# A one-hot sort on TensorE: float32 parts by subtraction, or bytes summed in a bank of their own

### What does this kernel compute?

```python
row = edge_index[0]
agg = jax.ops.segment_sum(edge_attr, row, num_segments=node_feats.shape[0])   # 6250 nodes
node_in = jnp.concatenate([node_feats, agg], axis=1)
h = node_in @ W1 + b1
out = h @ W2 + b2
...
x = _layernorm(x + out, axis=-1)
```

### What was edited?

The upper 16 bits of a value still go as bf16, with the node's number, into sums of their own (`upper`). The two lower bytes are read as unsigned whole numbers: ScalarE turns byte 1, times 256, and VectorE byte 0 into bf16, and both are summed in the second PSUM bank of the group (`lower`). ScalarE copies the upper sums as bf16 into the upper halves of the row buffer, and the lower sums as 16-bit whole numbers into the lower halves, in three copies for one. The fourth chunk of the upper sums lies in one bank that both groups in flight share (`p_last`, the bank that held the marks before); its copy comes first and releases it. The marks move into banks that are shared with others, with waits for that. GpSimd clears the row buffers once at the start.

```diff
-        rest1 = sb("rest1", [P, SORTS, T, D], f32)
-        low = sb("low", [P, SORTS, T, D], bf16)
+        byte0 = sb("byte0", [P, SORTS, T, D], bf16)
+        byte1 = sb("byte1", [P, SORTS, T, D], bf16)
...
+        def upper(g, k):
+            return p_last[:, g % 2 * DW:(g % 2 + 1) * DW] if k == C - 1 else p_sort[g % 2][:, k * DW:(k + 1) * DW]
+
+        def lower(g, k):
+            return p_sort[g % 2][:, 512 + k * D:512 + (k + 1) * D]
+
+
+        def p_mark(s):
+            return p_rank if s else p_y
...
+            nc.gpsimd.memset(rows[:, :, :], 0.0).then_inc(rows_cleared, 1)
             pool.wait_ge(hot_counted, NB)
...
+            def take_byte1(g):
+                if g == Y - 1:
+                    act.wait_ge(rest_loaded, DMA)
+                else:
+                    i = load_of(g)
+                    act.wait_ge(data_loaded[i % LSLOTS], DMA * (i // LSLOTS + 1))
+                if g >= SORTS:
+                    act.wait_ge(sorted_, g - SORTS + 1)
+                nc.scalar.activation(byte1[:, g % SORTS, :, :], tile_of(g)[:, :, 0:D].bitcast(u8)[:, :, 1::4], ACT.Copy,
+                                     scale=256.0).then_inc(byte1_ready, 1)
...
+                if g + 2 < Y:
+                    take_byte1(g + 2)
                 act.wait_ge(sorted_, g + 1)
                 if g >= RSLOTS:
                     act.wait_ge(*landed_before(g))
-                nc.scalar.copy(rows[:, g % RSLOTS, :].rearrange("p (h c) -> p h c", c=HALF),
-                               p_sort[g % 2][:, :].rearrange("p (h c) -> p h c", c=512)[:, :, 0:HALF]
+                to = rows[:, g % RSLOTS, :]
+                nc.scalar.copy(to[:, (C - 1) * DW:RW].bitcast(bf16)[:, 1::2], upper(g, C - 1)).then_inc(last_taken, 1)
+                nc.scalar.copy(to[:, 0:(C - 1) * DW].bitcast(bf16)[:, 1::2], p_sort[g % 2][:, 0:(C - 1) * DW])
+                nc.scalar.copy(to.rearrange("p (k c) -> p k c", c=DW)[:, :, 0:D].bitcast(u16)[:, :, 0::2],
+                               p_sort[g % 2][:, 512:512 + C * D].rearrange("p (k c) -> p k c", c=D)
                                ).then_inc(rows_ready, 1)
...
-                tile = tile_of(g)
-                high = tile[:, :, 0:D].bitcast(bf16)[:, :, 1::2]
-                nc.vector.tensor_tensor(rest1[:, g % SORTS, :, :], tile[:, :, 0:D], high, ALU.subtract
-                                        ).then_inc(rest_ready, 1)
-
-            def split_2(g):
-                dve.wait_ge(rest_ready, g + 1)
-                mid = rest1[:, g % SORTS, :, :].bitcast(bf16)[:, :, 1::2]
-                nc.vector.tensor_tensor(low[:, g % SORTS, :, :], rest1[:, g % SORTS, :, :], mid, ALU.subtract
-                                        ).then_inc(split_ready, 1)
+
+            def take_byte0(g):
+                nc.vector.tensor_copy(byte0[:, g % SORTS, :, :], tile_of(g)[:, :, 0:D].bitcast(u8)[:, :, 0::4]
+                                      ).then_inc(byte0_ready, 1)
...
-                split_1(g)
+                begin_group(g)
                 make_place(g)
-                split_2(g)
+                take_byte0(g)
...
             def mark(g):
                 pe.wait_ge(step_ready, g + 1)
+                s = g // BATCH
                 if g % BATCH == 0 and g:
-                    pe.wait_ge(both_ready, 2 * (g // BATCH))
-                nc.tensor.matmul(p_mark[:, g % BATCH * 2:(g % BATCH + 1) * 2], lhsT=step[:, g % 4, :],
+                    pe.wait_ge(ranks_ready, sum(len(parts_of(r)) for r in range(s)))
+                nc.tensor.matmul(p_mark(s)[:, g % BATCH * 2:(g % BATCH + 1) * 2], lhsT=step[:, g % 4, :],
                                  rhs=marks[:, g, :], start=True, stop=True).then_inc(marked, 1)
...
+                if c == 0 and s:
+                    pe.wait_ge(both_ready, 2 * s + 2)
...
-                pe.wait_ge(split_ready, g + 1)
+                pe.wait_ge(byte1_ready, g + 1)
+                pe.wait_ge(byte0_ready, g + 1)
                 tile = tile_of(g)
                 for k in range(C):
-                    at = k // 2 * 512 + k % 2 * DW
-                    to = p_sort[g % 2][:, at:at + DW]
+                    if k == C - 1 and g:
+                        pe.wait_ge(last_taken, g)
                     for t in range(T):
                         lhsT = place[:, g % SORTS, t, k * P:(k + 1) * P]
-                        nc.tensor.matmul(to, lhsT=lhsT, rhs=tile[:, t, :].bitcast(bf16)[:, 1::2],
+                        nc.tensor.matmul(upper(g, k), lhsT=lhsT, rhs=tile[:, t, :].bitcast(bf16)[:, 1::2],
+                                         start=(t == 0), stop=(t == T - 1))
+                        nc.tensor.matmul(lower(g, k), lhsT=lhsT, rhs=byte1[:, g % SORTS, t, :],
                                          start=(t == 0), stop=False)
-                        nc.tensor.matmul(to[:, 0:D], lhsT=lhsT, rhs=rest1[:, g % SORTS, t, :].bitcast(bf16)[:, 1::2],
-                                         start=False, stop=False)
-                        last = nc.tensor.matmul(to[:, 0:D], lhsT=lhsT, rhs=low[:, g % SORTS, t, :],
+                        last = nc.tensor.matmul(lower(g, k), lhsT=lhsT, rhs=byte0[:, g % SORTS, t, :],
                                                 start=False, stop=(t == T - 1))
                 last.then_inc(sorted_, 1)
```

More of the change, by code:

```diff
@@ L7, in bass_segment_sum_resnorm_kernel @@
     f32, i32, bf16, f16 = mybir.dt.float32, mybir.dt.int32, mybir.dt.bfloat16, mybir.dt.float16
-    u16 = mybir.dt.uint16
+    u16, u8 = mybir.dt.uint16, mybir.dt.uint8
     ALU = mybir.AluOpType
@@ L36, in bass_segment_sum_resnorm_kernel @@
     RW = C * DW
-    HALF = RW // 2
     Y = 324
@@ L270, in bass_segment_sum_resnorm_kernel @@
         p_raw = pb("p_raw")
-        p_mark = pb("p_mark")
+        p_last = pb("p_last")
         p_y = pb("p_y")
@@ L352, in bass_segment_sum_resnorm_kernel @@
         key_ready = sem("key_ready")
-        rest_ready = sem("rest_ready")
-        split_ready = sem("split_ready")
+        byte0_ready = sem("byte0_ready")
+        byte1_ready = sem("byte1_ready")
+        rows_cleared = sem("rows_cleared")
+        last_taken = sem("last_taken")
         sorted_ = sem("sorted")
@@ L617, in _ @@
                 make_step(g)
+            act.wait_ge(rows_cleared, 1)
+            take_byte1(0)
+            take_byte1(1)
             count = 0
@@ L771, in _ @@
             dve.wait_ge(raw_total_done, 1)
-            nc.vector.tensor_copy(total_c, p_mark[0:NB, 16:18]).then_inc(table_step, 1)
+            nc.vector.tensor_copy(total_c, p_last[0:NB, 16:18]).then_inc(table_step, 1)
             dve.wait_ge(table_step, 5)
@@ L799, in _ @@
             dve.wait_ge(begin_done, 1)
-            nc.vector.tensor_copy(begin, p_mark[0:NB, SEGS:SEGS + 1])
-            nc.vector.tensor_copy(first_k[:, :], p_mark[0:NB, 0:SEGS])
-            nc.vector.tensor_copy(totals[:, :], p_mark[0:NB, 32:32 + SEGS]).then_inc(table_step, 1)
+            nc.vector.tensor_copy(begin, p_last[0:NB, SEGS:SEGS + 1])
+            nc.vector.tensor_copy(first_k[:, :], p_last[0:NB, 0:SEGS])
+            nc.vector.tensor_copy(totals[:, :], p_last[0:NB, 32:32 + SEGS]).then_inc(table_step, 1)
             dve.wait_ge(table_step, 12)
@@ L891, in place_rows @@
                 dve.wait_ge(marked, s * BATCH + n)
-                halves = p_mark[:, 0:2 * n].rearrange("p (g h) -> p g h", h=2)
+                halves = p_mark(s)[:, 0:2 * n].rearrange("p (g h) -> p g h", h=2)
                 nc.vector.tensor_scalar(both[:, 0:n], halves[:, :, 0], row_2[:, :], None, ALU.add).then_inc(both_ready, 1)
@@ L958, in _, with begin_group @@
             finish_slots(0, 0, 0)
-            def split_1(g):
+            def begin_group(g):
                 if g == Y - 1:
@@ L1123, in _ @@
             for k in range(2):
-                last = nc.tensor.matmul(p_mark[0:NB, 16 + k:17 + k], lhsT=raw_cnt16[:, k, :], rhs=before[:, P:P + 1],
+                last = nc.tensor.matmul(p_last[0:NB, 16 + k:17 + k], lhsT=raw_cnt16[:, k, :], rhs=before[:, P:P + 1],
                                         start=True, stop=True)
@@ L1147, in _ @@
             pe.wait_ge(whole_ready, 1)
-            nc.tensor.matmul(p_mark[0:NB, 0:SEGS + 1], lhsT=before[0:NB, 0:NB], rhs=wide16[:, :], start=True, stop=True)
-            nc.tensor.matmul(p_mark[0:NB, 32:32 + SEGS], lhsT=before[0:NB, P:P + NB], rhs=wide16[:, 0:SEGS],
+            nc.tensor.matmul(p_last[0:NB, 0:SEGS + 1], lhsT=before[0:NB, 0:NB], rhs=wide16[:, :], start=True, stop=True)
+            nc.tensor.matmul(p_last[0:NB, 32:32 + SEGS], lhsT=before[0:NB, P:P + NB], rhs=wide16[:, 0:SEGS],
                              start=True, stop=True).then_inc(begin_done, 1)
@@ L1254, in _ @@
                     if n == 0:
+                        pe.wait_ge(both_ready, 2)
                         pe.wait_ge(x_loaded, 2 * DMA)
```

### What does the profiler show before the change?

How to read it: one execution, slowest core, us unless ns; L and a number is a source line. 1 busy time by engine, 2 the same in 40 slices (tenths; PEclk the granted TensorE clock), 3 DMA queues, 4 the chain that set the end, 5 groups by cost and what they waited for, 6 DMA issues and landing times.

```text
span 1707.1 us, 48519 instructions
## 1 busy us (share of the span) xinstructions
PE 1508.0 (88%) x16835; PEld 1377.9 (81%) x16835; DVE 1453.9 (85%) x3895; ACT 432.1 (25%) x1278; POOL 1062.2 (62%) x1013
## 2 busy tenths in 40 slices
PE   7368889879899899889979989989987999969997
PEld 3157778778789889789979978979987888869996
DVE  7499789799999799789979969979875888859997
ACT  7513334333223223223223322322111000000005
POOL 1212667767777777777777777777777777750000
PEclk9558999999999999899989999999998999989999
DMA  9653456668778788778878878878877999968882
GB/s 325 232 206 103 141 173 190 197 191 258 249 246 272 248 265 271 240 231 267 261 241 256 261 233 278 266 253 258 262 240 218 314 320 318 317 201 230 231 233 85
DMA packets 348006, 408.85 MB, mean 239 GB/s; under 512 B 30099, under 2 KB 237074, under 8 KB 347634
## 3 DMA queue, kind: packets, MB, share of 16 engines
q1 hardware_dynamic: 278966, 259.49, 51.1%
q0 software_dynamic: 48144, 133.61, 21.1%
q10 hardware_dynamic: 20652, 12.64, 2.5%
HBM read 252.47 MB, written 153.16 MB: 238 GB/s over the span
## 4 chain that ended last, share of the span: by engine, by line
PE 34%; POOL 31%; issue 13%; DVE 11%; ACT 5%; DMA 4%; DVEq 1%; SPq 0%; POOLq 0%; ACTq 0%
POOL bounce L533 23%; POOL bounce L543 8%; PE p_sort L1214 8%; PE p_sort L1232 6%; PE p_sort L1234 5%; PE p_sort L1236 5%; DMA bounce<-rows,row_at 4%; PE p_raw L1214 3%; PE p_y L1214 3%; ACT arena L605 2%; ACT pool_w L589 2%; DVE place L983 2%; DVE raw_scan L943 2%; PE p_rank L1178 1%; DVE low L976 1%
## 5 line engine op out<-in xcount | busy, mean ns | idle before, releaser
L533 POOL DMA_INDIRECT bounce<-raw,raw_at x642 | 688.8, 1073 | 195.7 <-issue 194.5
L1232 PE MATMUL p_sort<-data,place 128*128 128x129 bf16 x3876 | 713.6, 226 | 63.5 <-DVE low L976 53.0
L1234 PE MATMUL p_sort<-rest,place 128*128 128x128 bf16 x3888 | 714.1, 224 | 0.0
L1236 PE MATMUL p_sort<-low,place 128*128 128x128 bf16 x3888 | 713.1, 222 | 0.0
L991 DVE TENSOR_TENSOR onehot<-node_iota,blk 128x596 f32<-128x596 f32 x526 | 407.5, 775 | 84.3 <-DMA blk<-bounce 25.5
L543 POOL DMA_INDIRECT bounce<-rows,row_at x324 | 351.2, 1084 | 191.0 <-ACT rows L632 105.1
L1232 PEld LDWEIGHTS p_sort<-data,place 128*128 128x128 bf16 x3876 | 381.4, 98 | 77.8 <-issue 63.5
L632 ACT COPY rows<-p_sort 128x516 f32<-128x516 f32 x324 | 190.6, 588 | 863.0 <-PE p_sort L1236 623.8
L1234 PEld LDWEIGHTS p_sort<-rest,place 128*128 128x128 bf16 x3888 | 388.0, 100 | 7.0
L1236 PEld LDWEIGHTS p_sort<-low,place 128*128 128x128 bf16 x3888 | 383.9, 99 | 0.0
L1214 PE MATMUL p_sort<-onehot,blk 128*128 128x149 f32 x2304 | 339.6, 300 | 27.1 <-DVE onehot L991 23.6
(11 more groups left out here) (204 smaller groups left out, 984.6 us busy)
## 6 DMA issues: line engine op xcount, KB each, us to landing
blk<-bounce SPq DMA_DIRECT2D x526, 258.0 KB
data<-in_edge_attr_dram SPq DMA_DIRECT2D x161, 384.0 KB
raw<-in_edge_attr_dram SPq DMA_DIRECT2D x83, 384.0 KB
bounce<-zeros SPq DMA_DIRECT2D x5, 2064.0 KB, 18.6
bounce<-raw,raw_at POOLq DMA_INDIRECT x642
raw<-in_edge_attr_dram ACTq DMA_DIRECT2D x24, 384.0 KB
bounce<-zeros SPq DMA_DIRECT2D x22, 258.0 KB, 4.8
bounce<-zeros POOLq DMA_DIRECT2D x21, 258.0 KB, 5.0
```

The source lines that it names most:

```text
L533: pool.indirect_dma_start(out=bounce_e[:, :], out_offset=bass.IndirectOffsetOnAxis(ap=raw_at[:, n:n + 1], axis=0), in_=raw[:, n // T % RGR ...
L1232: nc.tensor.matmul(to, lhsT=lhsT, rhs=tile[:, t, :].bitcast(bf16)[:, 1::2], start=(t == 0), stop=False)
L1234: nc.tensor.matmul(to[:, 0:D], lhsT=lhsT, rhs=rest1[:, g % SORTS, t, :].bitcast(bf16)[:, 1::2], start=False, stop=False)
L1236: last = nc.tensor.matmul(to[:, 0:D], lhsT=lhsT, rhs=low[:, g % SORTS, t, :], start=False, stop=(t == T - 1))
```

### What were the times without the change?

| What | Value |
|---|---|
| median of 3 runs | 1709.89 us (1708.19 to 1711.98) |
| profiled execution, its own time | 1708.76 us |
| its span | 1707.1 us |
| TensorE matmul busy | 1508.0 us, 88% |
| TensorE weight load busy | 1377.9 us, 81% |
| VectorE busy | 1453.9 us, 85% |
| ScalarE busy | 432.1 us, 25% |
| GpSimd busy | 1062.2 us, 62% |

### What was predicted before the run?

Three engines take turns at the limit, GpSimd's scatters from 600 to 800 us; 1709.9 - 13 (first groups) - 10 (200 to 400 us) + 4 (ScalarE) gives about 1691 us, range 1667 to 1716 us.

### Did it help?

The edit saved 0.97% of the run time.

The changed kernel takes 1694.16 us (median of 4, 1688.23 to 1695.73) against 1710.02 us for the kernel before on the same chip (median of 4, 1708.19 to 1711.98): a ratio of 0.9903, 95% interval 0.9887 to 0.9918. The profiled execution has a span of 1694.1 us against 1707.1 us, so that the two traces are 13.0 us apart and the medians 15.9 us. The mean granted clock of TensorE is 0.947, against 0.945 before.

The account below looks back on a forecast made before the run.

Parts of the forecast that it names:

- 13 us from the first groups: Up to 200 us, some 20 groups: VectorE gains about 0.65 us per group, 13 us, nearly all on the path.
- 10 us from the stretch from 200 to 400 us: From 200 to 400 us: a third of the 30 us lost comes back, as TensorE is 88% busy there.
- 4 us for ScalarE: From 200 to 400 us: ScalarE works 1.2 us more per group, rows reach GpSimd 0.75 us later; charged 4 us.
- Where GpSimd sets the pace, nothing that VectorE saves counts: From 600 to 800 us: scatters and issue time fill about 193 of 200 us; VectorE and TensorE have slack.
- The issue time ahead of a scatter, reckoned at 0.27 us: L543's 191.0 us of idle time without 105.1 us for ScalarE, over 324 scatters: about 0.27 us each.
- the 105.1 us of waiting: GpSimd's wait for ScalarE's rows: 105.1 us, all that an earlier sort can give back.
- The way to the other side: TensorE's wait for the last chunk's copy hands on 0.75 us 79 times; GpSimd runs dry, 1746 us; slower: chance 0.25.

### Why was the prediction right in its sum and wrong in its terms?

The time came out 3 us from the forecast (1694.2 for 1691 us, forecast as 13 us from the first groups, 10 us from the stretch from 200 to 400 us, less 4 us for ScalarE). That is in part luck: the forecast left out 22.7 us of shorter scatters, and the waits after group 16, which it had fall by 6 us (the 10 less the 4), rose by 19.7 us, so that two errors of some 23 and 26 us nearly cancelled.

The main cause of the gain is that VectorE holds up GpSimd's scatters less. These 966 scatters set the pace, and they became 22.7 us shorter in sum (1040.0 to 1017.3 us), because VectorE's two subtractions, which read two operands from SBUF, held up scatters that met them, and the byte copy that replaced them, which reads one, does not. The other gain is 11.9 us less waiting up to group 16; the 19.7 us more of waiting after it took most of this back. With the changed kernel's byte copy replaced by a two-operand subtraction of the same length (548 for 539 ns), the scatters took 53.7 us more and the kernel 1738.3 us, 44 us more. With both subtractions of the kernel before replaced by one-operand byte copies of about the same length, and ScalarE's work as before, the kernel took 1686.0 us, 24 us less, and the scatters 33.7 us less. A scatter during whose 130th nanosecond a subtraction ran ended in the median 833 ns after it (1343 ns in all where 511 of the subtraction's 548 ns were still ahead), and one that met a byte copy took 958 to 962 ns in the median. Not all of this was kept: put down to what held them, the subtractions cost the scatters 49.1 us before and nothing after, and VectorE's one-hot of the blocks, which also reads two operands from SBUF, 45.4 us before and 69.8 us after.

The Trainium skill has a rule for this in "SBUF — State Buffer", section "Who interferes with whom": VectorE with two inputs from SBUF contends with a GpSimd instruction that reads SBUF, one with a single input outside the two-port modes does not, and the later one waits until the first is done. The traces agree, by the 833 ns above, for a scatter that takes its rows' places from SBUF, and by the byte copies. The same section infers that generating DMA descriptors is not stalled by a two-input operation; for these scatters the measurement says otherwise, and decides.

That both operands lie in SBUF matters here: an addition with its second operand in PSUM left scatters at 959 ns in the median (45 of them). But the number of operands is not the whole of it, for all 277 scatters that began 90 ns or more after the fp16 comparison that makes `place`, and met it, ended 824 to 845 ns after it too, though it reads one operand and a number per partition; why it holds them up and the byte copy does not, no run shows.

Point by point:

- Where GpSimd sets the pace, nothing that VectorE saves counts: this is the step that failed. It took a scatter's length for fixed. From group 86 on, the stretch went from 1105.0 to 1099.5 us although GpSimd's waits in it grew by 12.5 us (5.9 to 18.4 us), so shorter scatters gave some 18 us where, by the prediction, nothing was to be had.
- 13 us from VectorE's freed time in the first groups: right. From group 0 to group 16 the scatters took 68.0 us for 80.2 us, 12.2 us less; counted from the kernel's start, group 16's scatter began 11 us earlier (171.1 for 182.0 us). With one of the kernel before's two subtractions left out it was 8.7 and 6.5 us, and with both replaced by copies of the same length, so that VectorE stayed as busy, nothing (80.3 us).
- A third of the 30 us lost from 200 to 400 us comes back: wrong. From group 16 to group 86 the kernel took 240.1 us for 237.5 us. Much of the time lost there was the hand-over of the ranks, from which the places in the next batch are made: TensorE computes them, ScalarE takes them out of PSUM three groups later in its own order of work, and TensorE and VectorE wait for that, which VectorE's freed time did not shorten. With the ranks taken two groups earlier, this stretch took 221.2 us after the change and 221.3 us before it.
- 4 us for ScalarE's added work: mis-sized. The waits after group 16 rose by 19.7 us. The rise is the hand-over of the ranks: with them taken two groups earlier, the waits fell to 17.0 us, after the change (53.7 us) and before it (34.0 us) alike, and the changed kernel to 1657.4 us. But it is not all ScalarE's doing: with one-operand copies in place of the subtractions and ScalarE left as it was the waits rose by 13.7 us too, as they would if a GpSimd with shorter scatters comes sooner to rows that are not there. How the 19.7 us divide between the two was not settled; two pairs of runs that differ in ScalarE's work, though not in that alone, have waits of 47.7 and 53.7 us (byte copies on VectorE) and of 30.9 and 43.7 us (one subtraction on VectorE), which puts ScalarE's part at an estimated 6 to 13 us.
- Sizes: the three copies took 1.66 us (0.307 + 0.600 + 0.755) for an estimated 1.35, the byte copies 0.54 us for 0.45 and 0.46, so that VectorE gained 0.57 us per group and not 0.65, and ScalarE was 71% busy from 200 to 400 us (141.17 of 200), for about 75%. The issue time ahead of a scatter, reckoned at 0.27 us, is 0.30 us in the timeline: the 105.1 us of waiting that were taken off first held some of it.
- The way to the other side, that TensorE's wait for the last chunk's copy would run GpSimd dry, did not happen: with that chunk's sums moved into the group's own bank (four of its 129 columns left out to fit) the kernel took 1694.1 us, as with the shared one, and GpSimd's waits after group 16 were 51.7 us for 53.7 us.

### What carries over to other kernels?

Where GpSimd issues scatters at its limit, their length depends on what VectorE does beside them: look for operations with two operands from SBUF first, but measure the others too (here fp16 comparisons held scatters up too, and byte copies did not), and compare the scatter's mean with what it takes when none of them is in the way (here 958 ns in the median). Moving such work to a form that does not hold the scatters can be worth more than making it shorter (24 us here, at equal length), and taking out part of it can cost time (29 us here), if what is left falls in step with the scatters. A wait that comes back at fixed places of a loop is best read by those places; here they named a hand-over between two engines that an order two groups earlier removed.

### What did the runs show that was not expected?

- Leaving out one of two VectorE subtractions made the kernel 29 us slower (1738.08 for 1709.51 us): the scatters' mean went from 1077 to 1122 ns. From 420 to 1290 us, 165 of them met the remaining one with a median of 511 ns still to run, where 123 and 108 had met the two with 397 and 249 ns. That is half of the rise (49.1 to 72.2 us in the whole trace); the other half is the blocks' one-hot, which cost the scatters 68.1 us for 45.4 us.
- ScalarE's copy of 512 PSUM elements into 16-bit whole numbers took 755 ns, and that of 387 elements into bf16 600 ns, while one copy of 516 elements into float32 took 588 ns.
- VectorE's byte copy, 384 elements with a step of four bytes into bf16, took 539 ns, nearly as long as the subtraction of 384 elements that reads twice the operands (543 ns).
